# A gated linear-recurrence block: output gating moved to the tile's end, its transpose to another bank, and a new order of the side work

**Profile.** The page is one execution under the profiler, slowest core; times in us unless marked ns, Lnnn a source line. Parts: engine busy times, 40 slices in busy tenths (PEclk is TensorE's granted clock), DMA queues, the critical chain, the costliest instruction groups (busy, mean ns, idle before and its releaser), DMA issues.

```text
span 434.7 us, 5013 instructions
## 1 busy us (share of the span) xinstructions
PE 367.4 (85%) x1538; PEld 211.9 (49%) x1556; DVE 306.8 (71%) x544; ACT 224.6 (52%) x415; POOL 152.7 (35%) x157
## 2 busy tenths in 40 slices
PE   1989967774969898998989898988989899999984
PEld 1634544231544556544444556545544566555553
DVE  3889885797587883759696774668896737667641
ACT  1677679150343858463434858363534666443442
POOL 1002234533034150607052340607071516357342
PEclk9999989896999999999999999999999999999999
DMA  7612164232313132322313041423222143442400
GB/s 233 199 49 66 52 217 131 84 105 81 101 40 112 44 121 74 103 93 95 98 52 126 29 126 57 122 74 109 86 92 101 44 120 104 132 126 103 135 29 26
DMA packets 22411, 42.27 MB, mean 97 GB/s; under 512 B 4208, under 2 KB 8944, under 8 KB 22256
## 3 DMA queue, kind: packets, MB, share of 16 engines
q1 hardware_dynamic: 22384, 41.94, 30.0%
HBM read 34.59 MB, written 7.34 MB: 96 GB/s over the span
## 4 chain that ended last, share of the span: by engine, by line
PE 42%; DVE 27%; ACT 9%; issue 8%; DMA 7%; SPq 6%; POOL 1%; POOLq 0%; DVEq 0%; ACTq 0%
PE bank L481 10%; PE bank L412 9%; SPq L365 6%; PE bank L461 5%; DVE ca L1061 4%; PE bank L446 4%; DMA vt<-scr 4%; DVE vt L1101 3%; DVE bank L1106 3%; PE bank L406 2%; PE bank L508 2%; PE bank L399 2%; ACT ca L710 2%; DMA scr<-home 2%; DVE vt L1095 2%
## 5 line engine op out<-in xcount | busy, mean ns | idle before, releaser
L481 PE MATMUL bank<-vt 128*128 128x512 f32 x160 | 83.2, 618 | 22.2 <-DVE bank L1106 13.7
L1061 DVE SCALAR_TENSOR_TENSOR ca<-bank,convw,ca 128x511 f32<-128x511 f32 (+2 forms) x72 | 53.9, 748 | 21.8 <-ACT ca L710 19.9
L710 ACT ACTIVATE tf<-bank 128x512 f32<-128x512 f32 x32 | 19.1, 598 | 79.2 <-PE bank L461 79.2
L1106 DVE TENSOR_TENSOR bank<-bank,expo 128x512 f32<-128x512 f32 x60 | 41.6, 694 | 25.7 <-PE bank L481 25.7
L927 POOL TENSOR_TENSOR vt<-vt,expo 128x512 f32<-128x512 f32 x48 | 52.1, 1108 | 4.2 <-DMA vt<-scr 4.2
L481 PEld LDWEIGHTS bank<-vt 128*128 128x128 f32 x160 | 28.2, 192 | 45.6 <-issue 30.0
L944 POOL TENSOR_TENSOR xall<-xall,fout 128x256 f32<-128x256 f32 x16 | 16.5, 1031 | 90.1 <-DVE fout L1136 90.1
L461 PE MATMUL bank<-wq,xhi 128*128 128x512 bf16 x113 | 36.7, 397 | 12.3 <-issue 7.0
L412 PE MATMUL bank<-xnT,wi 128*128 128x512 f32 x96 | 45.1, 592 | 0.0
L916 POOL TENSOR_TENSOR hr<-hv,mhalf 128x1 f32<-128x1 f32 x16 | 8.6, 538 | 103.9 <-ACT hv L710 103.9
L461 PE MATMUL bank<-wq,xlo 128*128 128x512 bf16 x128 | 39.7, 393 | 0.0
(11 more groups left out here) (108 smaller groups left out, 715.1 us busy)
## 6 DMA issues: line engine op xcount, KB each, us to landing
scr<-home SPq DMA_DIRECT2D x16, 320.0 KB, 2.2
vt<-scr SPq DMA_DIRECT2D x16, 250.0 KB
vt<-scr SPq DMA_DIRECT2D x16, 220.0 KB
vt<-scr SPq DMA_DIRECT2D x32, 100.0 KB
vt<-scr SPq DMA_DIRECT2D x16, 200.0 KB
hh<-in_wf SPq DMA_DIRECT2D x6, 512.0 KB, 3.8
vt<-scr SPq DMA_DIRECT2D x16, 187.5 KB
vt<-scr SPq DMA_DIRECT2D x32, 75.0 KB
```

What stands on the lines that cost most here:

```text
L481: last = mm(SCAN[i % 2][:], vt[:, i % 2, k, DIN:VCOLS], vt[:, i % 2, k, 0:DIN], start=i == 0 and k == 0, stop=k != 3, skip_group_check=True)
L710: nc.scalar.activation(out_ap, in_ap, func, **kw).then_inc(s[name], 1)
L1061: stt(ca[:, c % 2, sh:SEQ], src[:, 0:SEQ - sh], convw[:, c, tap:tap + 1], ca[:, c % 2, sh:SEQ], ALU.mult, ALU.add).then_inc(s[name], 1)
L1106: v.tensor_tensor(acc, acc, decay((b % 2) * TPB + i, E_SCALE + k), ALU.mult).then_inc(s["scaled"], 1)
```

**Old kernel.**

| what | value |
|---|---|
| time, median of 3 runs | 435.56 us (435.52 to 436.01) |
| profiled execution: own time / span | 436.52 us / 434.7 us |
| busy share PE / PEld / DVE / ACT / POOL | 85% / 49% / 71% / 52% / 35% |
| granted TensorE clock, mean | 0.98 |
| chain that ended last | PE 42%, DVE 27%, ACT 9%, issue 8%, DMA 7%, SPq 6% |
| TensorE busy in 128 to 300 us / 300 to 415 us / 415 to 434.7 us | 154.03 of 172 / 107.65 of 115 / 11.70 of 19.7 |

**Reference program.**

```python
xn = layernorm(x)
# Mamba block
proj = xn @ in_proj_w.T                       # gate 512, xBC 768, dt 64
xBC  = silu(conv_b + causal_conv4(xBC, conv_w))
dt   = softplus(dt + dt_bias); A = -exp(A_log)
y    = ssd(x * dt, dt * A, B, C) + D * x      # decaying linear recurrence over the tokens
hg   = y * silu(gate)
s    = (hg * rsqrt(mean(hg * hg) + eps) * norm_w) @ out_proj_w.T
# feed-forward block, weights quantized to three levels per group of 64
g, u = split(xn @ wq_gu.T)
h    = silu(g) * u
f    = rms_norm(h) @ wq_p.T
out  = x + s * silu(f)
```

**Change tried.**

`gate_y` of a tile runs on GpSimd at that tile's end instead of the next tile's beginning. `turn_y`, the transpose of its result, moves on TensorE from behind the third stage to the head of the next tile, behind `turn_h`, and writes bank MB instead of TB[0]; on ScalarE `norm_y` and `turn_y` stand around `split_h`. VectorE takes the first factor before half 0, and the mask of the later rows before `skip`. In the table the gate projection of tile 0 and the first convolutions change places, and `back_x` 0 goes ahead of convolution 5. Some waits go with the bank.

```diff
--- before.py
+++ after.py
@@ -81,9 +81,9 @@
 SHARES = 5
 
 FRONT = {(-1, 3): [("turn_x", 0)],
-         (0, 0): [("dt", 0), ("gate", 0)], (0, 1): [("conv", 0)], (0, 2): [("conv", 1)],
+         (0, 0): [("dt", 0), ("conv", 0)], (0, 1): [("conv", 1)], (0, 2): [("gate", 0)],
          (1, 0): [("conv", 2)], (1, 1): [("gate", 1)], (1, 2): [("gate", 2)], (1, 3): [("gate", 3)],
-         (2, 0): [("conv", 3)], (2, 1): [("conv", 4)], (2, 2): [("conv", 5)], (2, 3): [("back_x", 0), ("decays", 0)],
+         (2, 0): [("conv", 3)], (2, 1): [("conv", 4)], (2, 2): [("back_x", 0), ("conv", 5)], (2, 3): [("decays", 0)],
          (3, 1): [("decays", 1)], (3, 2): [("back_x", 1), ("back_x", 2), ("back_x", 3), ("back_b", 0)]}
 USES = [(part, k) for at in sorted(FRONT) for part, k in FRONT[at] if part in ("conv", "gate")]
 DT_AT = {(1, 0): range(0, 2), (1, 1): range(2, 5), (1, 2): range(5, 9), (1, 3): range(9, 12)}
@@ -515,7 +515,7 @@
             def turn_y(t):
                 pe.wait_ge(s["hg_sb"], t + 1)
                 for c in range(DIN // P):
-                    last = nc.tensor.transpose(TB[0][:, P * c:P * (c + 1)], hg[:, P * c:P * (c + 1)], ident)
+                    last = nc.tensor.transpose(MB[:, P * c:P * (c + 1)], hg[:, P * c:P * (c + 1)], ident)
                 last.then_inc(s["hgT_ps"], 1)
 
             def mamba_down(t):
@@ -540,8 +540,7 @@
                             pe.wait_ge(s["xnat_sb"], bb * TPB)
                         front_a(bb)
                     elif part == "dt":
-                        if b > 0:
-                            pe.wait_ge(s["mamba_out"], b * TPB - 1)
+                        pe.wait_ge(s["hgT_sb"], b * TPB + i)
                         front_dt(bb)
                     elif part == "gate":
                         front_gate(bb, k, dst)
@@ -549,7 +548,6 @@
                         channels(bb, k, dst)
                     elif part == "decays":
                         pe.wait_ge(s["dt_step"], (bb + 1) * DT_STEPS)
-                        pe.wait_ge(s["hgT_sb"], b * TPB + i)
                         exponents(bb, DECAYS[k])
                     elif part == "back_x":
                         back_x(bb, k, False)
@@ -585,6 +583,9 @@
                         if i == 0 and more:
                             pe.wait_ge(s["xlo_sb"], (b + 2) * KT)
                         turn_h(t - 1)
+                        if t > 1:
+                            pe.wait_ge(s["mamba_out"], t - 1)
+                        turn_y(t - 1)
                     if i == TPB - 1 and more:
                         pe.wait_ge(s["conv_out"], (b + 2) * NCH)
                         prepare(b + 1, 0)
@@ -597,8 +598,6 @@
                         ffn_down(t - 1)
                     stage(b, i, 2)
                     side(b, i, 0)
-                    if t > 0:
-                        turn_y(t - 1)
                     if i < TPB - 1:
                         fold(b, i)
                     side(b, i, 1)
@@ -609,10 +608,6 @@
                     if t > 0:
                         if i == 0 and more:
                             pe.wait_ge(s["dt_raw"], b + 2)
-                        elif t > 1:
-                            pe.wait_ge(s["mamba_out"], t - 1)
-                        elif more:
-                            pe.wait_ge(s["dt_raw"], 2)
                         mamba_down(t - 1)
                     side(b, i, 4)
 
@@ -699,8 +694,8 @@
             turn_h(TILES - 1)
             pe.wait_ge(s["ffn_out"], TILES - 1)
             ffn_down(TILES - 1)
+            pe.wait_ge(s["mamba_out"], TILES - 1)
             turn_y(TILES - 1)
-            pe.wait_ge(s["mamba_out"], TILES - 1)
             mamba_down(TILES - 1)
 
 
@@ -794,7 +789,7 @@
 
             def turn_y(t):
                 act.wait_ge(s["hgT_ps"], t + 1)
-                run(hgT[:], TB[0][:], ACT.Copy, "hgT_sb")
+                run(hgT[:], MB[:], ACT.Copy, "hgT_sb")
 
             def side(b, i, j):
                 for bb, part, k in parts_of(b, i, j):
@@ -828,16 +823,15 @@
                         act.wait_ge(s["item_ps"], b * N_ITEMS + item(i, "off"))
                         conv_silu(b + 1, CC)
                     if t > 0:
+                        norm_y(t - 1)
                         split_h(t - 1)
+                        turn_y(t - 1)
                     if i == TPB - 1 and more:
                         home_g(t + 1, 0)
                     half(b, i, 1)
                     if t > 0:
-                        norm_y(t - 1)
                         ffn_out(t - 1, i - 1, t > 2)
                     side(b, i, 0)
-                    if t > 0:
-                        turn_y(t - 1)
                     side(b, i, 1)
                     norm_h(b, i)
                     side(b, i, 2)
@@ -946,8 +940,6 @@
             def sequence(b):
                 for i in range(TPB):
                     t = b * TPB + i
-                    if t > 0:
-                        gate_y(t - 1, i - 1, (t - 1) % (2 * TPB))
                     pre(b, i)
                     start_y(b, i)
                     if 0 < i < TPB - 1:
@@ -959,6 +951,7 @@
                     if i == TPB - 1 and b + 2 < BATCH:
                         front_a(b + 2)
                     rsqrt(hv[:], hr[:], "h_var", "h_rstd", t + 1)
+                    gate_y(t, i, t % (2 * TPB))
                     if t > 0:
                         join(t - 1, i - 1)
 
@@ -974,7 +967,6 @@
             pool.wait_ge(s["xr_in"], 16)
             for b in range(BATCH):
                 sequence(b)
-            gate_y(TILES - 1, TILES - 1, (BATCH - 1) % 2 * TPB + TPB - 1)
             norm_y(TILES - 1, TILES - 1)
             join(TILES - 1, TILES - 1)
 
@@ -1156,21 +1148,21 @@
                     norm = b + 2 if i == TPB - 1 and b + 2 < BATCH else 0
                     if ahead:
                         home_x(nb, ni, b * N_ST + min(i + 1, N_ST))
+                    if i > 0:
+                        scale(b, i, 0)
                     if t > 0:
                         dve.wait_ge(s["h_norm"], t)
                     half(b, i, 0)
-                    if i > 0:
-                        scale(b, i, 0)
                     if t > 0:
                         split_h(t - 1, 0)
                     scale(b, i, 1)
                     if t > 0:
                         split_h(t - 1, 1)
+                    mask(t, i, range(2, NV))
                     if ahead:
                         skip(nb, ni)
                     half(b, i, 1)
                     scale(b, i, 2)
-                    mask(t, i, range(2, NV))
                     if norm:
                         front_stats(norm)
                         front_var(norm)
```

**Forecast.** TensorE is nearly always busy from batch 1 to 2, so gains must come from its waits and VectorE's order at tile heads: 3.5 + 4 + 3.5 + 1.5 - 1.2 - 3 = 8.3 us off 435.56, so 427.3 us; range 422.5 to 432.5.

**After the run.** Faster: a run takes 3.2% less time than it did.

The changed kernel takes 422.17 us (418.65 to 423.61, median of 4 runs) where the kernel before takes 435.54 us; the ratio is 0.968, with a 95% interval of 0.965 to 0.971. It is faster by 13.4 us.

What follows compares the result with a forecast made beforehand.

Steps and rivals of the forecast that it cites:

- The table: Tile 0 of batches 1 and 2: gate-up stops go, 3.5 us; back_x ahead of conv 5 hides the copy, 4 of 4.9 us.
- The first factor: Tile heads: first factor ahead of half 0 closes VectorE's 0.69 us idle; with turn_y there, 0.4 us for nine tiles, 3.5 us.
- The wait for the mask: Before the third stage: TensorE's 6.5 us wait mostly stays, since VectorE has the same work in another order.
- The path of y: Middle of the tile: taking turn_y out gives TensorE back about 0.4 us in some four tiles, 1.5 us.
- The loss in the last batch: Last batch: half 1 and its factor, 0.7 us each, now follow the late-landing mask; the tail grows some 1.2 us.
- the strongest way to a slower time: Mask holds up skip factor and half 1 in last-batch tiles, turn_y delays all other heads: about 438 us; slower 0.08.
- The 3 us held back: Taken off the gain because a wait that goes partly returns on VectorE, which trails TensorE at most tile heads.

**Why the prediction had the direction right and the size wrong.**

The forecast was 427.3 us, a gain of 8.3 us, with a range down to 422.5; measured were 422.17 us and a gain of 13.4.

**The main cause.** TensorE waits less in the eleven tiles that carry side work for the next batch: they take 249.3 us instead of 267.9, with the same 367 us of TensorE work in the whole kernel. Three parts carry this. With each put back alone in the changed kernel, these tiles take longer by 9.9 us (the table that says where the next batch's products run: 431.86 us in all), 7.8 us (VectorE's first factor ahead of its first half: 428.67 us) and 6.8 us (gate_y at the tile's end, turn_y at the head of the next and in another bank: 425.34 us). The sum, 24.5 us, is more than the 18.6 us won. The parts overlap, and with the table or the factor put back TensorE's clock also fell in tiles where it was 1.00 before and after the change. The 13.6 us between the two profiled executions are 18.6 from these tiles and 0.4 from the start section, less 5.4 that the last batch loses (76.2 us instead of 70.8). The fourth part, the earlier mask, works against the gain: with it alone put back the kernel takes 416.91 us and the last batch 70.3.

**The table was put at 7.5 us and was worth somewhat more.** Of this, 3.5 us were for tile 0 of two batches, where a gate product takes the place of a convolution that the next gate-up product waits for. That held: with the old table they are 1.7 us longer each. The other 4 us were for three tiles in which the transpose of x now stands ahead of the last convolution, so that its copy hides. They measured 6.8 us (3.0, 1.9 and 1.9): the whole wait for the copy goes, 4.9 us in the kernel before. The 3.0 us hold a fall of the clock to 0.50 that came only with the old table in otherwise changed code, where the output product of that tile took 3.28 instead of 1.89 us.

**The first factor was put at 0.4 us a tile, 3.5 us in all; this step failed.** Alone on the kernel before it shortens the eleven tiles by 7.4 us, 5.9 of them behind the first tile, where the clock was the same. The forecast priced the 0.69 us for which VectorE stood idle ahead of the second factor, and took off for turn_y, which now stands in the same head of TensorE. It did not price the two waits of TensorE that hang on VectorE's sequence, 6.2 us for the first factor (one of the nine stops that it counted, 0.45 us, is for another) and 6.5 for the mask. In tile 1 of batch 2 the wait for the first factor fell from 0.54 us to nothing and that for the mask, at the third stage, from 0.66 to 0.17 us, and the tile shrank by just their sum, 1.03 us. What turn_y costs at the head was not measured by itself; its bank makes TensorE wait 3.2 us in four stops.

**The wait for the mask was put at nothing ("mostly stay"); this failed with it.** That moving the mask would win nothing, because VectorE has the same work to do in either order, was right: with the mask put back the eleven tiles are 1.4 us shorter. But the wait did not stay. The first factor alone takes it from 6.5 to 4.4 us, and with everything changed except the mask's place it is 2.2 us, 1.6 of them in the last tile.

**The path of y was put at 1.5 us; this step failed too.** The forecast counted turn_y's own time on TensorE in four tiles. With the old path the eleven tiles take 6.8 us longer, 6.0 of them in the last tiles of the three batches. There the decays share turn_y's bank and wait for ScalarE's copy out of it, 2.27 us from the third stage to the first decay product instead of 0.87. The wait for that copy was in the diff, among the lines taken out, and in the profile before, and was given no price:

```profile
PE bank L446 <- issue: 2.2, 3, 0.7
```

**The loss in the last batch was put at 1.2 us, and was 5.4.** The 1.2 us were for half 1 (VectorE's second gate-up half) and a factor, which now follow the mask and with it the landing, the arrival of the last gathered rows. That piece is there: in three runs with the early mask and an undisturbed clock the end comes 19.6 to 19.7 us after the start of the last mask, and 18.4 us with the late one. Two more came with it.

In the changed kernel it is 21.3 us: TensorE, after idling behind the mask, lost its clock (0.50 in a stretch of the last tile), and four products took 3.55 us there that take 1.96 with the mask put back. The run with home copied earlier shows the same fall and 21.4 us. The early mask alone does not bring it: with the table, the factor or the path of y put back, and the mask still early, the clock stayed at 1.00, and the last batch took 72.8, 71.8 and 71.4 us.

The other 2.5 us lie between tile 12's head and the start of the last mask, 54.9 us instead of 52.4. There the mask stops VectorE at the landings, with the skip factor (for the recurrence's direct term) behind it: TensorE waited 3.2 us in three stops for it, and for none with the mask put back. That is half of what the forecast named as the strongest way to a slower time, priced there at 438 us. But the transfers run through this stretch too. The first write of home (the rows that the scratch tensor holds and the gathers read) starts 3.1 us later against tile 12's head than before, since ScalarE copies home behind norm_y, split_h and turn_y and the tile ahead is shorter. With the mask put back the stretch is 3.0 us shorter, and the first write was 2.0 us faster in that execution. How much of the 2.5 us is the mask's stays open.

**The 3 us held back for waits that return on VectorE** had no row behind them. Two such waits did come, 3.2 us for turn_y's bank and 3.2 us for the skip factor, but the second of them belongs to the mask, and the gains above are net of the first. The two errors, gains too low by about 6 us and the loss in the last batch too low by 4, have opposite signs, which with the 3 us leaves the forecast 5 us too high. That it missed by no more is in part luck.

**What stays open.** What makes the clock fall in one run and not in another is not settled, nor how much the mask's place costs in the last batch beside the uneven times of the writes. Nor is it settled whether the last batch could gain from gathers that start sooner: with home copied 1.6 us sooner the kernel took 422.99 us, but that order also lengthened the last tile of each batch, and one write of that run took 4.5 us.

**What to carry to other kernels.**

Every engine of this kernel runs its operations in a fixed order, so one that waits for a transfer holds up all that stands behind it. Ahead of work that other engines wait for, the mask cost little as long as its rows had landed (1.4 us in eleven tiles), and more once the engines waited for the landings: with it behind that work the kernel took 416.91 us instead of 422.17, and nearly all of the difference lies in the last batch, though part of it there may be the uneven times of the writes. Where one engine is what another waits for over a whole stretch, price a new order by that engine's whole sequence to the next hand-over, not by one idle gap; and when a change moves work to another buffer, price the waits that go with the old one.

**What the runs showed of the hardware that was not expected.**

VectorE and GpSimd were slower side by side. `gate_y` at the tile's end now runs beside VectorE's scaling of two gathered pieces; on the timeline of the changed kernel, and then with the old path of y, where GpSimd does it elsewhere:

```profile
340.33 2.37 DVE L1087 TENSOR_TENSOR vt<-vt,expo 128x512 f32<-128x512 f32 x2
```

```profile
347.85 1.29 DVE L1095 TENSOR_TENSOR vt<-vt,expo 128x512 f32<-128x512 f32 x2
```

The pair takes 2.37 us beside it and 1.29 without. GpSimd's operation ran from 339.90 for 1.65 us there, and took 1.27 us in the run with the old path, at 352.35. This line's 32 operations went from a mean of 767 ns before to 996 ns, 7.3 us in all, which is more than VectorE's 5.2 us of added busy time. In the changed kernel the mask of 128x384 took 0.55 us beside a 128x1 operation of GpSimd and up to 1.44 us beside its larger ones. The Trainium skill, "SBUF — State Buffer", section "Who interferes with whom", says that a VectorE instruction with two inputs in SBUF contends with a GpSimd instruction that reads SBUF; the two pairs above agree with it.

TensorE's clock fell inside a busy kernel, in places where TensorE had waited for another engine. A window of the changed kernel's last tile (from:to, length; busy us and instructions of PE, PEld, DVE, ACT and POOL; granted TensorE clock, DMA share, GB/s):

```profile
405.00:407.00 2.00, 2.00 (x3) 0.67 (x2) 0.00 (x0) 0.02 (x1) 0.00 (x0) 0.50 0.00 0
```

TensorE had worked for 0.44 and 1.12 us of the two stretches of 2 us before it, then ran at 0.50 of its clock, the 1.2 GHz level. With the first factor put back it fell in the head of tile 2 of two batches, and with the old table in tiles 1 and 2 of batch 0. How long TensorE had worked does not tell these runs from the others: in the two stretches of 2 us from the start of the last mask it was 0.97 and 1.10 us in the changed kernel, but 0.51 and 1.12 us with the mask put back and 0.60 and 1.21 us with the old path of y, and in these two the clock stayed at 1.00. The Trainium skill, "TensorE: Matmul & The Clock Gate", section "What's actually happening", has two levels, 1.2 and 2.4 GHz, set by how busy the array has been; the two levels agree with these rows.

The write of `home` to the scratch tensor takes 2.2 us from issue to landing at the median, but some took much longer: 4.16 us in the changed kernel's first round of the last batch, 4.53 us in the last round with home copied earlier, 4.41 us in the last round of the kernel before. What delays it was not looked for. Such a write is in the chain that leads to the last landing, so it may have a part in the spread of the changed kernel's times (418.65 to 423.61).
